# Two attention stages in sequence: where the second one's normalisation and first operands are made

### What does this kernel compute?

```python
x = L0_attn_x                                   # (8, 512, 128)
xn = _layernorm(x, axis=-1)
x = x + _L0_attn_ref(xn, ...) + _L0_ffn_ref(xn, ...)   # causal attention, 16 heads of 8; quantised projection
xn = _layernorm(x, axis=-1)
x = x + _L1_attn_ref(xn, ...) + _L1_ffn_ref(xn, ...)   # attention, 16 heads of 8; then 6 layers of windowed attention and FFN
return x

def _layernorm(x, axis=-1, eps=1e-05):
    m = jnp.mean(x, axis=axis, keepdims=True)
    v = jnp.var(x, axis=axis, keepdims=True)
    return (x - m) / jnp.sqrt(v + eps)
```

### What does the change do?

Row statistics of batch b - 2 for the second attention are computed on VectorE in the first attention's batch b, from batch 2 on, and GpSimd centres, squares and scales those rows; the rows of batch 7 are normalised on VectorE inside the second attention. The second attention's batch 0 gets its transposes, Q, K and V in batch 7 of the first attention, and its parts are written and its groups 0 and 1 packed there. The packed operands, the parts, V and `xT` are allocated once for both stages, and the ring has 4 slots in both. The padding rows are set at the start of the first attention, by ScalarE (rows 64 to 95 of each slot) and GpSimd. The phase between the two stages is gone. Further, the first batch's Q is packed before its K is written, K of that batch is transposed two steps earlier, and the second attention's ScalarE copies a group's sums at the last step of a group instead of at the first step of the next.

```diff
-RING0 = 3
+RING0 = 4
...
-        def normalise_rows(block, src, sem, sums, sqs):
...
+        both = outer.enter_context(ExitStack())
+        QT = sb("QT", [P, RING, GH, T], BF16, both)
+        KT = sb("KT", [P, RING, GH, T], BF16, both)
+        QP = sb("QP", [P, 3, T], BF16, both)
+        KP = sb("KP", [P, 3, T], BF16, both)
+        QR = sb("QR", [P, T], F32, both)
+        KR = sb("KR", [P, T], F32, both)
+        VV = sb("VV", [P, 4 * NT * NV0 * PAD], F32, both)
+        V1 = VV[:, :].rearrange("p (b t h k) -> p b t h k", b=4, t=NT, h=NV0)
+        V2 = VV[:, :].rearrange("p (b t h k) -> p b t h k", b=2, t=NT, h=H)
+        xT = sb("xT", [P, T], F32, both)
+        MXS = sb("MXS", [P, 2, NT, GH, PAD], BF16, both)
+        lsq = sb("lsq", [P, NT, D], F32, both)
...
+                NEXT = {(B - 1, 0, 0): 0, (B - 1, 0, 2): 1, (B - 1, 0, 3): 2, (B - 1, 1, 0): 3}
...
-                steps = (grid(-2, (0, 1)) + grid(-1, (0,)) + [(-2, 3, 0)] + grid(-1, (1,))[0:3] + [(-2, 3, 2)] + grid(-1, (1,))[3:] + grid(-2, (2,)) + [x for b in range(B + 1) for x in grid(b, range(NG))])
+                steps = (grid(-2, (0, 1)) + grid(-1, (0,)) + [(-2, 3, 0)] + grid(-1, (1,))[0:1] + [(-2, 3, 2)] + grid(-1, (1,))[1:] + grid(-2, (2,)) + [x for b in range(B + 1) for x in grid(b, range(NG))])
...
-                    written(0)
-                    packed(0)
+                    sp.wait_ge(s_rw, 2 * RING)
+                    for op in range(2):
+                        written(0, (op,))
+                        packed(0, (op,))
                     packed(1)
                     written(1)
...
+                    for op, parts, to, ready, sent in ((0, QP, QT, s_rq1, s_wq1), (1, KP, KT, s_rk1, s_wk1)):
+                        sp.wait_ge(ready, 3)
+                        for c in range(3):
+                            sp.dma_start(scratch[0, op, c], parts[:, c, :]).then_inc(sent, 16)
+                        sp.wait_ge(sent, 48)
+                        for s in range(2):
+                            sp.wait_ge(s_sc, GH * (GROUPS + s - RING0 + 1))
+                            for r in range(3):
+                                for c in range(3):
+                                    at = HD * (3 * r + c)
+                                    src = scratch[0, op, c if op == 0 else (r + c) % 3, s * GH * HD:(s + 1) * GH * HD]
+                                    sp.dma_start(to[at:at + HD, s, :, :], src.rearrange("(h e) t -> e h t", e=HD)).then_inc(s_pk1, 16)
+                    sp.wait_ge(s_pk1, 2 * PACK)
...
+                        if (b, j, k) in NEXT:
+                            item = NEXT[b, j, k]
+                            claim(s_e1, item + 1)
+                            if item == 0:
+                                pe.wait_ge(s_l1, 1)
+                                for i in range(NT):
+                                    ins = pe.transpose(PS[:, 7, cols_(i)], XL[:, 0, 1 + i, :], ident)
+                            elif item < 3:
+                                pe.wait_ge(s_e1, 1)
+                                ins = pe.matmul(PS[:, 7, :], W1q[:, (item - 1) * D:item * D], xT[:, :], start=True, stop=True)
+                            else:
+                                for i in range(NT):
+                                    ins = pe.matmul(PS[:, 7, cols_(i)], xT[:, cols_(i)], W1q[:, 2 * D:3 * D], start=True, stop=True)
+                            ins.then_inc(s_p1, 1)
...
+                            if n == 0:
+                                act.wait_ge(s_ct, 16)
+                            if n < 2:
+                                some = CT[MROW - PAD:MROW, 0:T].unsqueeze(1).to_broadcast([PAD, GH, T])
+                                for r in range(RING):
+                                    act.activation((QT, KT)[n][MROW - PAD:MROW, r, :, :], some, ACT.Copy, scale=0.0).then_inc(s_rw, 1)
+                        if (b, j, k) in NEXT:
+                            item = NEXT[b, j, k]
+                            act.wait_ge(s_p1, item + 1)
+                            if item == 0:
+                                act.wait_ge(s_qk, NT * B)
+                                act.activation(xT[:, :], PS[:, 7, :], ACT.Copy).then_inc(s_e1, 1)
+                            elif item < 3:
+                                act.wait_ge((s_rq, s_rk)[item - 1], 3 * B)
+                                act.activation((QR, KR)[item - 1][:, :], PS[:, 7, :], ACT.Copy).then_inc(s_e1, 1)
+                            else:
+                                act.wait_ge(s_pv, NT * NG * (B - 2))
...
+                        if 2 <= b:
+                            d = b - 2
+                            if (j, k) == (0, 0):
+                                dve.wait_ge(s_x1, d + 1)
+                                link(dve.tensor_reduce(sums[:, 0, d, :], X1[:, d * NT:d * NT + NT, :], AX.X, ALU.add))
+                                dve.tensor_scalar(sums[:, 0, d, :], sums[:, 0, d, :], -1.0 / D, None, ALU.mult).then_inc(s_mn, 1)
+                            if (j, k) == (1, 0):
+                                dve.wait_ge(s_c1, d + 1)
+                                link(dve.tensor_reduce(sums[:, 1, d, :], lsq[:, :, :], AX.X, ALU.add))
+                                link(dve.tensor_scalar(sums[:, 1, d, :], sums[:, 1, d, :], 1.0 / D, 1e-5, ALU.mult, ALU.add))
+                            if (j, k) == (1, 2):
+                                left = [NRS]
+
+                                def rooted(ins):
+                                    left[0] -= 1
+                                    if left[0]:
+                                        link(ins)
+                                    else:
+                                        ins.then_inc(s_iv, 1)
+
+                                rsqrt(rooted, sums[:, 2, d, :], sums[:, 1, d, :], sums[:, 3, d, :])
...
+                    link(pool.memset(MXS[:, :, :, :, :], 0.0))
+                    for r in range(RING):
+                        link(pool.memset(KT[MROW:P, r, :, :], 1.0))
...
+                    def next_normal(d):
+                        o = XL[:, d, 1:SLOTS, :]
+                        pool.wait_ge(s_mn, d + 1)
+                        link(pool.tensor_tensor(o, X1[:, d * NT:d * NT + NT, :], spread(sums[:, 0, d, :]), ALU.add))
+                        pool.tensor_tensor(lsq[:, :, :], o, o, ALU.mult).then_inc(s_c1, 1)
+                        pool.wait_ge(s_iv, d + 1)
+                        pool.tensor_tensor(o, o, spread(sums[:, 2, d, :]), ALU.mult).then_inc(s_l1, 1)
+
+                    def next_parts(item, rest, to, ready, sent):
+                        pool.wait_ge(s_e1, item + 1)
+                        pool.wait_ge(sent, 48 * B)
+                        for i in range(3):
+                            pool.tensor_copy(to[:, i, :], rest[:, :]).then_inc(ready, 1)
+                            if i < 2:
+                                pool.wait_ge(ready, i + 1)
+                                link(pool.tensor_tensor(rest[:, :], rest[:, :], to[:, i, :], ALU.subtract))
...
                     for n in range(B):
+                        if n >= 4:
+                            next_normal(n - 4)
                         rotated(n, 0)
                         rotated(n, 1)
                         parts(n, 0, QR, QP, s_rq, s_wq)
                         parts(n, 1, KR, KP, s_rk, s_wk)
+                    next_normal(B - 4)
+                    pool.wait_ge(s_pv, NT * NG * (B - 2))
+                    pool.memset(V2[:, 0, :, :, HD:HD + 1], 1.0).then_inc(s_vz1, 1)
+                    pool.wait_ge(s_vz1, 1)
+                    link(pool.memset(V2[:, 0, :, :, HD + 1:PAD], 0.0))
+                    next_parts(1, QR, QP, s_rq1, s_wq)
+                    next_parts(2, KR, KP, s_rk1, s_wk)
+                    next_normal(B - 3)
+                    next_normal(B - 2)
...
-                @block.gpsimd
-                def _(pool):
-                    pool.memset(MXS[:, :, :, :, :], 0.0).then_inc(s_v0, 1)
-                    pool.wait_ge(s_v0, 1)
-                    pool.memset(QT[MROW - PAD:MROW, :, :, :], 0.0).then_inc(s_v0, 1)
-                    pool.wait_ge(s_v0, 2)
-                    pool.memset(KT[MROW - PAD:MROW, :, :, :], 0.0).then_inc(s_v0, 1)
-                    pool.wait_ge(s_v0, 3)
-                    pool.memset(KT[MROW:P, :, :, :], 1.0)
-
-                normalise_rows(block, X1, names, sums, sqs)
...
-                    written(0)
-                    packed(0)
-                    packed(1)
...
-                    for item in (XT_, Q_, K_, V_):
-                        prep(0, item)
...
-                            if k == 0 and 0 <= t - 3 < GROUPS:
-                                act.wait_ge(s_pv, NT * (t - 2))
-                                if t >= 4:
-                                    act.wait_ge(s_og, t - 3)
-                                act.activation(OT[:, :], PS[:, 6, :], ACT.Copy).then_inc(s_oe, 1)
...
```

(107 more changed lines are left out.)

### What did one profiled run look like?

The page is one execution under the profiler, slowest core; times in us unless marked ns, Lnnn a source line. Parts: engine busy times, 40 slices in busy tenths (PEclk is TensorE's granted clock), DMA queues, the critical chain, the costliest instruction groups (busy, mean ns, idle before and its releaser), DMA issues. The chain is left out here.

```text
span 4483.1 us, 164432 instructions
## 1 busy us (share of the span) xinstructions
PE 4084.4 (91%) x68421; PEld 2657.4 (59%) x68421; DVE 3334.1 (74%) x5539; ACT 2364.9 (53%) x3396; POOL 2580.4 (58%) x3623
## 2 busy tenths in 40 slices
PE   4894899979999899998999989999889999899997
PEld 2552233336776566765676755677657676567665
DVE  7775888847877677876787866877668886678875
ACT  2663677745554455554455544555445555455553
POOL 4442111038777178772778735778447776377870
PEclk9996999989999999999999999999999999999999
DMA  2220111122332132321332312332213332123220
GB/s 79 85 81 27 61 55 52 50 54 75 83 78 68 35 82 76 84 72 30 79 79 76 84 40 63 78 82 76 59 47 79 79 80 71 34 77 84 76 71 20
DMA packets 216770, 298.39 MB, mean 67 GB/s; under 512 B 44240, under 2 KB 110800, under 8 KB 215376
## 3 DMA queue, kind: packets, MB, share of 16 engines
q1 hardware_dynamic: 216144, 288.46, 23.9%
HBM read 58.13 MB, written 14.68 MB: 16 GB/s over the span
## 5 line engine op out<-in xcount | busy, mean ns | idle before, releaser
L1483 ACT ACTIVATE ls_r<-PS 128x1024 f32<-128x1024 f32 x192 | 196.5, 1023 | 786.1 <-PE PS L1324 786.1
L1618 DVE TENSOR_REDUCE ls_ss<-ls_r 128x16 f32<-128x1024 f32 x384 | 465.6, 1214 | 99.1 <-ACT ls_r L1520 99.1
L1608 DVE TENSOR_TENSOR ls_a<-PS,TC 128x1024 f32<-128x1024 f32 x384 | 467.2, 1218 | 96.2 <-ACT ls_r L1483 92.5
L1227 POOL TENSOR_TENSOR ls_a<-ls_a,ls_q 128x1024 f32<-128x1024 f32 x192 | 453.4, 2361 | 102.7 <-DVE ls_q L1613 102.7
L1613 DVE TENSOR_TENSOR ls_q<-PS,TS 128x512 f32<-128x512 f32 x768 | 491.1, 681 | 0.0
L1247 POOL TENSOR_TENSOR ls_a<-ls_a,ls_q 128x1024 f32<-128x1024 f32 x192 | 456.2, 2376 | 0.0
L1389 PE MATMUL PS<-WQ,ls_xsT 128*128 128x512 f32 x768 | 399.5, 643 | 4.3 <-issue 4.1
L1324 PE MATMUL PS<-WQ,ls_xsT 128*128 128x512 f32 x768 | 385.3, 625 | 16.2 <-issue 10.6
L1415 PE MATMUL PS<-WO,ls_r 128*128 128x128 f32 x3072 | 398.0, 283 | 0.7 <-ACT ls_r L1524 0.7
L1520 ACT ACTIVATE ls_r<-PS 128x1024 f32<-128x1024 f32 x186 | 190.7, 1025 | 391.4 <-PE PS L1389 391.4
L961 DVE TENSOR_REDUCE mxs<-PS 128x2 f32<-128x1024 f32 x256 | 306.4, 1220 | 92.2 <-PE PS L836 89.5
(11 more groups left out here) (252 smaller groups left out, 8634.6 us busy)
## 6 DMA issues: line engine op xcount, KB each, us to landing
ls_vb<-ls_vt SPq DMA_DIRECT2D x1152, 130.0 KB
ls_vb<-ls_vt SPq DMA_DIRECT2D x672, 65.0 KB
QT<-scratch SPq DMA_DIRECT2D x576, 32.0 KB
KT<-scratch SPq DMA_DIRECT2D x576, 32.0 KB
ls_xs<-XL SPq DMA_DIRECT2D x42, 256.0 KB, 3.3
WQ<-wqkv SPq DMA_DIRECT2D x6, 1536.0 KB, 6.6
ls_vb<-ls_vz SPq DMA_DIRECT2D x96, 65.0 KB
scratch<-QP SPq DMA_DIRECT2D x48, 128.0 KB, 1.8
```

Of the source, the lines that this page charges most:

```text
L1227: pool.tensor_tensor(a4[:, 1], a4[:, 1], b4[:, 1], ALU.add).then_inc(s_ck, 1)
L1608: nc.vector.tensor_tensor(v4(A[fq])[:, a], src, tab, ALU.mult).then_inc(done, 1)
L1618: nc.vector.tensor_reduce(ss[:, fq, a * H:a * H + H], v4(SQ)[:, a], AX.X, ALU.add).then_inc(done, 1)
```

### How fast was the old version?

| | before |
|---|---|
| time, median of 3 runs | 4484.28 us (4479.58 to 4497.95) |
| the profiled execution | 4484.98 us |
| its span | 4483.1 us |
| TensorE busy | 4084.4 us (91%) |
| VectorE busy | 3334.1 us (74%) |
| GpSimd busy | 2580.4 us (58%) |
| ScalarE busy | 2364.9 us (53%) |
| DMA, mean | 67 GB/s |

### Did it help?

The kernel now needs 1.6% less time.

| | before | after |
|---|---|---|
| time, median | 4483.28 us (4 runs, 4479.58 to 4497.95) | 4413.24 us (4 runs, 4408.27 to 4421.74) |
| the profiled execution, its span | 4484.98 us, 4483.1 us | 4421.74 us, 4419.9 us |
| end of the first attention | 383.85 us | 399.27 us |
| first score matmul of the second attention | 451.77 us | 403.75 us |
| end of the second attention | 953.52 us | 886.80 us |

The ratio is 0.9839, 95% interval 0.9819 to 0.986: 70 us less. The median lies just inside the low end of the forecast range (4412 us); the ratio times the median before gives 4411.1 us, just outside. The profiled execution was the slowest of the four after, so its span shows 63.2 us of the 70.

The account below looks back on a forecast made before the run. At the seam only a chain was taken to bound the kernel. Terms -63 + 4 + 3 + 3 + 6 + 2 - 10 - 2 = -57, with an allowance -54, gave 4430 us, range 4412 to 4452 us.

Parts of the forecast that it names:

- The seam: Between the two attentions: 67.9 us with TensorE hardly working; all moves under the first attention except a barrier, 63 us go.
- the term for the earlier copy of the sums: Second attention: copying sums a step earlier takes up part of TensorE's 26.4 us wait for them; 10 us credited.
- The start: Start of the kernel: 2 us shorter, earlier packing against eight more fills on ScalarE.
- Batch 7: First attention's last batch: about 4 us more TensorE work, plus 6 us for VectorE waiting on GpSimd's late squares.
- VectorE's statistics: First attention: two reductions and ten root steps per batch, about 4 us against 9 idle; 3 us charged for all batches.
- the tail: End of the first attention, the steps finishing its last batch: 2 us charged.
- The 3 us charged for normalising batch 7's rows in the second attention: Second attention: VectorE's work on the rows of batch 7 there adds 3 us.
- the 3 us kept for waits that could not be seen: Whole kernel: a small allowance for unseen waits, taking the forecast from -57 to -54 us.
- The way to a slower kernel: Seven batches: VectorE and GpSimd wait mutually, TensorE stalls some 10 us each; about 4491 us; slower overall given 0.01.

### Why was the prediction right in its direction and too small in its size?

The main cause of the 70 us is that the chain between the two attentions, 67.9 us in which TensorE hardly worked, went under stages that have room for it: the first score matmul of the second attention follows the last residual of the first after 4.48 us, and the first attention got only 15.4 us longer for it. The second cause, some 20 us, is the earlier copy of the second attention's sums, which alone took the kernel before from 4482.4 to 4462.9 us.

- The seam, forecast 63 us shorter: measured 63.4 us. One barrier stayed, 4.48 us where the forecast kept 5. The two parts of the chain could be told apart: with batch 0's operands made at the start of the second attention again, the seam took 27.1 us and the kernel 4423.2 us. At the end of the second attention that kernel is 56.3 us ahead of the kernel before. 20.3 of these are what the copy brought alone, so by subtraction about 36 us come from moving the normalisation, which was not run alone, and another 10.4 us from the operands.
- The step that failed is the term for the earlier copy of the sums: the forecast credited 10 us of the 26.4 us that TensorE waited for them, and about twice that was to be had. The copy moved alone shortened the second attention by 20.3 us, and the wait fell from 14.5 us to 2.4 in 16 groups. The mechanism was right and the size was not. The move takes one exponential of ScalarE, 0.6 us, from between the last value matmul and the copy in each of 32 groups, and on a stage that TensorE fills to 55 of 60 us each of these counts. With 20 in place of 10 the same sum gives about 4420 us.
- The start was forecast 2 us shorter and came out 3.3 us longer, so that term had the wrong sign. The forecast weighed the earlier packing against more fills on ScalarE. The first score matmul did come 2.2 us earlier (63.09 against 65.27 us), but GpSimd's fills, which moved there too, hold VectorE up: three operations on the first batch's 128x4 row sums took 0.82, 1.58 and 1.82 us while GpSimd filled and 0.17 us each before. The first transposes came 3.7 us later for it, the second batch's normalised Q and K 3.3 us later (61.73 against 58.45 us), and this delay stayed. No run moved these fills alone.
- Batch 7 was forecast 10 us longer, 4 for TensorE's new work and 6 for a wait that the order of GpSimd's program makes. It got 8.9 us longer up to the residual written in it, and as foreseen VectorE waited 11.9 us (forecast some 10) and TensorE 4.7 us for it. With GpSimd squaring the rows of batch 5 before it splits the new Q and K, instead of after, both waits were gone, that batch took 25.7 us in place of 31.8, and the kernel took 4407.3 us. With the second attention's operands out of it batch 7 took 22.2 us, beside 22.9 in the kernel before.
- VectorE's statistics were charged 3 us over all batches, and the tail, the steps that finish batch 7, 2 us. Four middle batches together took 158.4 us against 157.4 before, so VectorE's extra 2.7 us in each were nearly hidden; batch 6 took 2.6 us more, with a granted clock of 0.95 in place of 1.00, and the tail 0.3 us less. That the terms of the first attention add up to 13 us and 15.4 were measured is partly luck: the start's miss of 5 us was offset in part by smaller ones the other way.
- The 3 us charged for normalising batch 7's rows in the second attention, and the 3 us kept for waits that could not be seen, hardly show: that stage got 18.7 us shorter, as much as with the copy alone but for 1.6 us.
- Added up, the first attention, the seam and the second attention got 66.7 us shorter, where the forecast said 54. The other 3 us of the 70 lie within the spread of the runs.
- The way to a slower kernel, a mutual wait of VectorE and GpSimd in every batch, did not come: a long wait came in batch 7 alone, where GpSimd had to split Q and K first.

### What carries over to other kernels?

When a chain of preparation stands between two stages, read the idle engine time of the stage before it, and then the order of each engine's program at the new place: the work fitted, and the one wait that it made came from a producer that had other work queued ahead. A wait of 0.9 us that comes back in every group of a stage that one engine fills is worth what is taken off it, times the groups: here 0.6 us in each of 32 groups gave some 20 us. An engine's fills are not free for the others where they are moved to: look at what shares that time. For differences under some 20 us compare stages in the traces and the clock in them; the whole time can hide or show such a difference by the clock alone.

### What did the runs show of the hardware?

- While GpSimd filled 32x8192 bf16 (6.92 us), VectorE's scale of 128x4 numbers took 5.62, 5.03 and 5.03 us, and its sums and its additions of 128x512 ran at 0.68 and 0.69 us as always. With the fills off GpSimd the eight scales took 0.175 us on average. The Trainium skill, "SBUF — State Buffer", section "Who interferes with whom", says that VectorE and GpSimd share a pair of ports that one of them holds for a whole instruction, that `tensor_scalar` can need it and that `tensor_reduce` on trn2 never does: the rows agree, since each long scale ended with a fill and the sums kept their 0.68 us.
- A stretch of low TensorE activity at one place in every batch can cost more than the wait in it: after 1.55 us of work in 2.5 the granted clock was 0.54 and then 0.78 (1.00 is 2.4 GHz and 0.50 is 1.2 GHz, the two levels; values between are means), and eight matmuls took 1.88 us in place of 1.06. It need not: the kernel before has the same wait of 0.89 us at that place, and its granted clock over the whole batch was 1.00. The Trainium skill, "TensorE: Matmul & The Clock Gate", section "A second HAM failure mode: psum-queue depth-cycling", describes a kernel in which short idle gaps between groups of matmuls make the clock swing. The kernel with the copy put back does so; the kernel before, with the same gaps, does not, so the gaps alone do not decide it here.
- Much of the spread of the runs goes with the clock: of 13 runs of the kernel before, the shortest took 4472.0 us at a mean clock of 0.973 and the longest 4495.1 us at 0.968; 0.005 of 4483 us is 22 us, and they differ by 23. Over all 13 it is not the whole: with time times (1 - mean clock) taken off, they still differ by up to 10.6 us, some of which is the rounding of the clock.
